# Clearing, loading and turning in the first two tiles of a two-layer FFN kernel

### What is the reference?

```python
# layer 0: a mixing matrix per sample, from a softmax over 8 kernels
att   = softmax(mlp(cond))                          # 128 x 8
agg_w = einsum('bk,koi->boi', att, weight)          # 128 x 32 x 32
mixed = einsum('boi,bih->boh', agg_w, x) + (att @ bias_k)[:, :, None]
logits = mixed @ gate_w.T + expert_bias             # top 1 of 4
x = x + mixed @ W_up.T + lora_of_top1(mixed)        # rank 8
# layer 1: grouped convolution (9 taps, 4 groups), context bias
c = conv1d(x, weight, groups=4, pad=4) + ctx[:, :, None] + bias
x = x + c @ W_base.T + b_base + lora_of_top2(c)     # 8 experts, rank 16
```

### What does the change do?

- GpSimd no longer clears mix_all in one memset; ScalarE clears it in four pieces, two after the softmax's exponential and two after taps_q. The stores into mix_all wait for all four.
- The load of base's second half is issued after the broadcast of the first rows instead of before their readback. The expert bias has its own semaphore, so its reader no longer waits for b_base.
- In tile 1, z(1) is turned by TensorE between the two halves of conv(0), and ScalarE and VectorE split it before they take up conv(0)'s output. VectorE's low_part of the last fill (b_lo) comes after c_lo, and TensorE waits for it only before the second half of the base product.

```diff
--- before.py
+++ after.py
@@ -141,7 +141,7 @@
 
         in_cond, in_mlp = sem("in_cond"), [sem(f"in_mlp{n}") for n in range(3)]
         in_mix, in_bias, in_ctx, in_conv = sem("in_mix"), sem("in_bias"), sem("in_ctx"), sem("in_conv")
-        in_rows, in_b1 = sem("in_rows"), sem("in_b1")
+        in_rows, in_b1, in_ebias = sem("in_rows"), sem("in_b1"), sem("in_ebias")
         in_up, in_base = [sem("in_up0"), sem("in_up1")], [sem("in_base0"), sem("in_base1")]
         in_small0, in_a1, in_fside, in_gate = sem("in_small0"), sem("in_a1"), sem("in_fside"), sem("in_gate")
         x_in = [sem("x_in0"), sem("x_in1")]
@@ -324,12 +324,12 @@
 
             sp.wait_ge(aggb_ready, 1)
             sp.dma_start(rows_dram.rearrange("(b o) -> b o", b=B), agg_b[:]).then_inc(rows_out, 16)
-            load_base(1)
             sp.wait_ge(rows_out, 16)
             sp.dma_start(rows[:, 0:EARLY], rows_dram[0:EARLY].partition_broadcast(P)).then_inc(rows_in[0], 16)
+            load_base(1)
             load_x(1, 1)
             sp.dma_start(g1_raw[:], w_gate).then_inc(in_gate, 16)
-            sp.dma_start(ebias_s[:], ebias.partition_broadcast(P)).then_inc(in_rows, 16)
+            sp.dma_start(ebias_s[:], ebias.partition_broadcast(P)).then_inc(in_ebias, 16)
             for g in range(GP):
                 sp.dma_start(fside_s[:, g:g + 1], fside.rearrange("(g o a) -> g o a", g=GP, a=1)[g].unsqueeze(0)
                              .to_broadcast([NP, CG, 1])).then_inc(in_fside, 16)
@@ -358,7 +358,7 @@
                     sp.dma_start(rows[:, cols], rows_dram[cols].partition_broadcast(P)).then_inc(rows_in[1], 16)
                 if isinstance(i, int) and i == 2:
                     sp.wait_ge(mixb_out, 16)
-                    sp.wait_ge(mix_zero, 1)
+                    sp.wait_ge(mix_zero, 4)
                     for s in range(SPT):
                         rows_s = slice(s * C, (s + 1) * C)
                         sp.dma_start(mix_all[rows_s, :, rows_s],
@@ -389,7 +389,6 @@
             pool.iota(iota_e[:], [[1, E0], [0, R0]], base=0, channel_multiplier=0,
                       allow_small_or_imprecise_dtypes=True).then_inc(consts_ready, 1)
             pool.memset(x1s[:], 0.0).then_inc(consts_ready, 1)
-            pool.memset(mix_all[:], 0.0).then_inc(mix_zero, 1)
 
             def make_prod(t):
 
@@ -453,7 +452,7 @@
                         pool.tensor_tensor(xq_lo[:, gp], xq[:, gp], xq_hi[:, gp], ALU.subtract)\
                             .then_inc(xqlo_done, 1)
                     if isinstance(i, int) and i == 1:
-                        pool.wait_ge(in_rows, 32)
+                        pool.wait_ge(in_rows, 16)
                     if once(i + 1):
                         pool.wait_ge(x_in[1 - par], (i + par) * 8 + 16)
                     pool.wait_ge(x1_done, 2 * i)
@@ -538,6 +537,15 @@
             act.wait_ge(att_step, 3)
             act.wait_ge(table_loaded, 2)
             act.activation(ex[:], lg[:], ACT.Exp, bias=negm[:, 0:1], accum_out=exsum[:, 0:1]).then_inc(exp_done, 1)
+
+            def clear_mix(part):
+
+                rows_s = slice(part * NT // 4, (part + 1) * NT // 4)
+                act.activation(mix_all[:, rows_s].rearrange("p t o -> p (t o)"),
+                               ident[:, 0:1].to_broadcast([P, NT // 4 * P]), ACT.Copy, scale=0.0).then_inc(mix_zero, 1)
+
+            clear_mix(0)
+            clear_mix(1)
             for n in range(LB_FILL):
                 high_part(n)
             y_high(0)
@@ -549,6 +557,8 @@
             for g in range(GP):
                 act.activation(taps_q[:, :, g], windows, ACT.Copy, scale=parity_of[:, g:g + 1])\
                     .then_inc(taps_ready, 1)
+            clear_mix(2)
+            clear_mix(3)
 
             def body(i, par):
                 if isinstance(i, int) and i == 1:
@@ -573,9 +583,11 @@
 
                     act.wait_ge(ht_done, i - 1)
                     act.activation(hT_hi[:], ps_turn[:, 0, 0:P], ACT.Copy).then_inc(hthi_done, 1)
+                if isinstance(i, int) and i == 1:
+                    z_high(i)
                 if once(i - 1):
                     conv_out(i - 1)
-                if once(i):
+                if once(i) and not (isinstance(i, int) and i == 1):
                     z_high(i)
                 if isinstance(i, int) and i == 0:
                     high_part(NF1)
@@ -713,7 +725,7 @@
             mix_sums(1, 1)
             mix_blocks(1, 0)
             mix_blocks(1, 1)
-            dve.wait_ge(in_rows, 32)
+            dve.wait_ge(in_ebias, 16)
 
             def turned_low(t):
 
@@ -845,10 +857,12 @@
                     dve.wait_ge(consts_ready, 1)
                     dve.wait_ge(fill_lo, NF2 + 1)
                     dve.tensor_copy(slots, iota8[:]).then_inc(slots_ready, 1)
+                if isinstance(i, int) and i == 1:
+                    z_low(i)
                 if once(i - 1):
                     conv_sum(i - 1)
                     turn_c(i - 1, 0)
-                if once(i):
+                if once(i) and not (isinstance(i, int) and i == 1):
                     z_low(i)
                 if once(i - 1):
                     turn_c(i - 1, 1)
@@ -856,8 +870,6 @@
                     x1_sum(i, par)
                 if isinstance(i, int) and i == 0:
                     low_part(NF1)
-                if isinstance(i, int) and i == 1:
-                    low_part(NF2 + 2)
                 if once(i - 2):
                     out_sum(i, par, 0)
                 if once(i - 1):
@@ -866,6 +878,8 @@
                     for gp in range(GP):
                         dve.tensor_tensor(chunk_major(c_lo, gp), turned(gp), chunk_major(c_hi, gp), ALU.subtract)\
                             .then_inc(clo_done, 1)
+                if isinstance(i, int) and i == 1:
+                    low_part(NF2 + 2)
                 if once(i - 2):
                     out_sum(i, par, 1)
                 if once(i + 1):
@@ -1065,15 +1079,16 @@
                     if last and once(i - 2):
                         turn_hw(i - 2)
                     conv(i - 1, 0, turn_hw if once(i - 2) and not last else None)
+                    if isinstance(i, int) and i == 1:
+                        pe.wait_ge(fill_lo, NF - 1)
+                        turn_z(1)
                     conv(i - 1, 1)
                 elif last:
                     turn_hw(i - 2)
                 if once(i):
-                    if isinstance(i, int) and i == 1:
-                        pe.wait_ge(fill_lo, NF - 1)
-                    if isinstance(i, int) and i < 2:
+                    if isinstance(i, int) and i == 0:
                         turn_z(i)
-                    else:
+                    elif not isinstance(i, int) or i > 1:
                         up_half(i, 0, slice(0, HALF), up_done, turn_z)
                     if isinstance(i, int) and i == 0:
                         make_ctx()
@@ -1097,11 +1112,12 @@
                     fill(NF1 + 2)
                     turn_taps()
                 if isinstance(i, int) and i == 1:
-                    pe.wait_ge(fill_lo, NF)
                     pe.wait_ge(slots_ready, 1)
                 if once(i - 1):
 
                     for j, width, done in ((0, L1W, basegate_done), (1, HALF, base_done)):
+                        if isinstance(i, int) and i == 1 and j == 1:
+                            pe.wait_ge(fill_lo, NF)
                         after(pe, out_done, (i - 2) * 2 + 1 + j)
                         for q in range(NQ):
                             if j == 0 and q == 0:
```

### Where does the old version spend its time?

How to read it: one execution, slowest core, us unless ns; L and a number is a source line. 1 busy time by engine, 2 the same in 40 slices (tenths; PEclk the granted TensorE clock), 3 DMA queues, 4 the chain that set the end, 5 groups by cost and what they waited for, 6 DMA issues and landing times.

```text
span 367.2 us, 9140 instructions
## 1 busy us (share of the span) xinstructions
PE 347.5 (95%) x2593; PEld 340.9 (93%) x2593; DVE 241.3 (66%) x981; ACT 135.7 (37%) x410; POOL 200.4 (55%) x229
## 2 busy tenths in 40 slices
PE   2878799999999999999999999999999999999975
PEld 1768789999999999999999999999999999999974
DVE  4657788666667666666667667666666766766653
ACT  4244434333343333434333333343433333344330
POOL 8485556555545556665445545666544555566430
PEclk9989999999999999999999999999999999999999
DMA  7744349443323333333433333234433333232221
GB/s 158 191 130 100 59 156 177 120 89 86 86 58 57 79 78 74 85 86 86 86 75 68 57 81 75 76 86 86 86 86 76 63 59 81 75 77 58 60 59 59
DMA packets 54301, 31.98 MB, mean 87 GB/s; under 512 B 43868, under 2 KB 44300, under 8 KB 54288
## 3 DMA queue, kind: packets, MB, share of 16 engines
q1 hardware_dynamic: 39632, 27.68, 31.1%
q10 hardware_dynamic: 14416, 3.73, 7.2%
q0 software_dynamic: 240, 0.41, 0.4%
HBM read 14.35 MB, written 8.93 MB: 63 GB/s over the span
## 4 chain that ended last, share of the span: by engine, by line
PE 85%; DMA 4%; DVE 3%; POOL 2%; issue 2%; SPq 1%; ACT 1%; ACTq 0%; DVEq 0%; POOLq 0%
PE ps_base L1110 20%; PE ps_up L943 17%; PE ps_base L1115 10%; PE ps_up L948 8%; PE ps_mix L1005 7%; PE ps_mix L965 6%; PE ps_conv L965 6%; PE ps_base L1090 6%; PE ps_up L990 2%; DMA bbase_s<-in_L_ffn_b_base 2%; DMA wmix_s<-in_L_cond_weight 1%; PE ps_turn L974 1%; PE ps_turn L982 1%; DMA xq<-x1s 1%; DVE x1s L733 0%
## 5 line engine op out<-in xcount | busy, mean ns | idle before, releaser
L474 POOL TENSOR_TENSOR y_lo<-y,y_hi 128x512 fp32r<-128x512 f32 x30 | 38.7, 1291 | 116.4 <-ACT y_hi L536 116.4
L1110 PE MATMUL ps_base<-base_hi,c_hi 128*128 128x392 f32 (+1 forms) x256 | 78.1, 322 | 2.7 <-ACT c_hi L590 1.3
L1110 PE MATMUL ps_base<-base_lo,c_hi 128*128 128x392 f32 (+1 forms) x256 | 75.3, 311 | 0.0
L943 PE MATMUL ps_up<-up_hi,y_hi 128*128 128x292 f32 (+1 forms) x256 | 71.9, 303 | 1.9 <-DVE up_lo L630 1.9
L943 PE MATMUL ps_up<-up_lo,y_hi 128*128 128x292 f32 (+1 forms) x256 | 69.6, 293 | 0.0
L453 POOL TENSOR_TENSOR xq_lo<-xq,xq_hi 128x260 fp32r<-128x260 f32 x64 | 47.6, 744 | 25.8 <-ACT xq_hi L518 25.8
L462 POOL TENSOR_TENSOR x1b<-x1s,bbase_s 128x256 f32<-128x256 f32 x64 | 56.7, 912 | 0.0
L943 PEld LDWEIGHTS ps_up<-up_hi,y_hi 128*128 128x128 f32 x256 | 49.1, 192 | 3.0 <-DVE up_lo L630 2.2
L1110 PEld LDWEIGHTS ps_base<-base_hi,c_hi 128*128 128x128 f32 x256 | 48.2, 188 | 3.4 <-DVE ot L768 2.2
L943 PEld LDWEIGHTS ps_up<-up_lo,y_hi 128*128 128x128 f32 x256 | 49.0, 192 | 0.0
L1115 PE MATMUL ps_base<-base_hi,c_lo 128*128 128x392 f32 (+1 forms) x256 | 48.5, 311 | 0.0
(11 more groups left out here) (181 smaller groups left out, 656.6 us busy)
## 6 DMA issues: line engine op xcount, KB each, us to landing
xt<-in_x SPq DMA_DIRECT2D x32, 256.0 KB, 2.7
out_x<-ot SPq DMA_DIRECT2D x32, 256.0 KB, 2.0
xq<-x1s SPq DMA_DIRECT2D x160, 32.5 KB, 2.1
xq<-x1s ACTq DMA_DIRECT2D x96, 32.5 KB, 2.2
rows<-agg_rows SPq DMA_DIRECT2D x2, 597.0 KB, 4.7
wbase_raw<-in_L_ffn_W_base SPq DMA_DIRECT2D x2, 512.0 KB, 5.7
rows<-agg_rows SPq DMA_DIRECT2D x1, 598.0 KB, 4.5
wup_raw<-in_L_ffn_W_up ACTq DMA_DIRECT2D x2, 256.0 KB, 6.2
```

Of the source, the lines that this page charges most:

```text
L474: pool.tensor_tensor(y_lo[:], y32[:], y_hi[:], ALU.subtract).then_inc(ylo_done, 1)
L943: pe.matmul(into, y_hi[:, k], w[:, k, cols], start=(k == 0 and w is up_hi), stop=False, skip_group_check=True)
L1110: pe.matmul(ps_base[:, j, 0:width], c_hi[:, q], w[:, q, j, 0:width], start=(q == 0 and w is base_hi), stop=False, skip_group_check=True)
```

### What were the times without the change?

| what | us |
|---|---|
| median of 3 runs | 371.08 (368.75 to 371.11) |
| the profiled execution's own time | 368.96 |
| span of the profile | 367.2 |
| TensorE matmuls busy | 347.5 (95%) |
| VectorE busy | 241.3 (66%) |
| GpSimd busy | 200.4 (55%) |
| ScalarE busy | 135.7 (37%) |

### Did it help?

Run time stayed within half a per cent, down by 0.45%.

The changed kernel takes 367.83 us (median of 17 runs, 366.45 to 369.63). The kernel before, measured beside it, takes 368.97 us (median of 17 runs, 367.54 to 371.11). The ratio is 0.9955, 95% interval 0.9933 to 0.9977: faster by 0.2 to 0.7%, which is 0.8 to 2.5 us; the two medians lie 1.14 us apart. Ratios leave out the few runs of the kernel before that fell in a slower state (432 us and more) and are not quotients of the medians printed beside them. The profiled execution took 369.63 us, with a span of 367.8, at the upper end of those runs, so lengths of spans are not compared here, only what happens inside them.

What follows compares the result with a forecast made beforehand. TensorE, without notable idle time from 48 us, was taken as the bound, so early gains last. Front terms of 3.1 us together and 1.2 in tile 1 summed to 4.3: 371.08 to 366.8, forecast 366.5, range 363.6 to 369.0.

Steps and rivals of the forecast that it cites:

- The first term: At the front: without GpSimd's memset, VectorE's copy to wmix_rep ends near 7.4 and the softmax moves too: 2.1 us.
- The second term: At the front: with the rows sent before base's second half, y(0) no longer waits for them: 0.98 us.
- The clock: TensorE from 20 to 25 us, granted 0.72: a shorter wait may give a little back, forecast 366.5 us.
- The feared loss: Base's second half lands late; GpSimd's reordering, xtp(0) and the fills stall by 5 us, and the time ends at 372 us.

### Why the range held and the sum did not

The forecast was 366.5 us, from a sum of 4.3 us off 371.08. Measured were 367.83 us, with a gain of 0.8 to 2.5 us. The time fell inside the range, but of the three terms of the sum only one arrived. The outcome held likeliest, faster by over 1% (0.64), did not come; the gain is 0.2 to 0.7%.

**The main cause of the measured gain** is the tile-1 part: z(1) turned inside conv(0), and base's product no longer waiting for b_lo. Done alone it took 367.04 us against 369.11, ratio 0.9953 (0.9933 to 0.9973), as much as the whole change (0.9955). The forecast put it at 1.2 us, the distance from c_hi's end (40.72) to base's start (41.89). The trace shows 41.89 against 40.52, 1.37 us, with z(0) turned at 26.27 in both: the product now starts 0.14 us behind c_hi instead of 1.17, and c_hi itself was ready 0.34 us sooner. This step held. How much of it comes from the early z(1) and how much from the later b_lo was not measured apart.

**The first term, 2.1 us for the copy freed from the memset, failed at its second half.** That the memset held the copy was right: wmix_rep took 0.68 us instead of 2.81 and the softmax came 1.95 us earlier. The Trainium skill, "SBUF — State Buffer", section "Terms", describes a port pair that VectorE and GpSimd arbitrate for, where "the loser fully blocks"; the 2.81 us that ended 0.54 us behind the memset agree. The failed step is the next one: the forecast carried the softmax's 2.1 us over to y(0) and z(0) in full. y(0) needs the bias rows, which go through DRAM, and that store, issued 1.95 us earlier (10.85 instead of 12.80), landed at 14.56 instead of 14.38. Base's first half, 512 KB issued at 6.73, landed at 14.3. With that load moved behind the rows, the store landed in 2.32 us instead of 3.71; issued from ScalarE's queue instead, it took 3.81. So the load in flight held it, and its place in a queue did not. The Trainium skill, "DMA: Bandwidth & Descriptors", section "Queues, rings and completion order", says that a DMA's semaphore increment lands only after every earlier write of the same DMA engine, across its queues. The traces show an earlier delay, which that order of completions does not explain: the store's own packets were late. Issued at 10.85 from ScalarE's queue, the store moved its first packet at 12.80 and its last at 14.06, as base's last packets moved too. In the kernel before, issued as the load was ending, all its packets moved from 13.66 to 13.88; with the load moved behind the rows, from 11.69 to 12.13. The row that could have warned was in the profile before: base's first half landed at 6.41 + 7.8 = 14.2, and the store at 14.38.

**The second term, 0.98 us from sending the rows ahead of base's second half, was zero.** The rows took 4.8 us with base's second half ahead of them and 4.46 with it behind, and 4.46 to 5.48 in the four kernels that sent it behind. A load issued right behind still slows them: held until the rows had landed, it let them land in 3.44 us, and with GpSimd's load moved away too in 3.13.

**The clock had the wrong sign.** The forecast hoped for a shorter wait ahead of tile 0's up product. TensorE finished the turns of W_up earlier and waited for the same y(0), 2.97 us instead of 1.94, and the granted clock from 20 to 25 us was 0.50 instead of 0.72. From the up product's start to z(0)'s turn it took 5.65 us, against 5.52 before and 4.58 in the execution with the tile-1 part alone, which ran there at 1.00. So the 0.13 us that y(0) did gain was gone when z(0) was turned, at 26.27 in both traces. Single executions vary here, but all runs together say the same. The mean granted clock of a run was 0.988 to 1.000 in the kernel before (median 0.995) and 0.995 to 1.000 with the tile-1 part alone; it was 0.988 to 0.991 with the front part alone, and 0.986 to 0.999 in the whole change (median 0.992). The front part alone (ScalarE's clears, base's second half later, the bias's own semaphore) measured 1.0030 (1.0006 to 1.0054): no gain, and some cost. Whether it costs anything inside the whole change stays open, since the times of the whole and of the tile-1 part alone cannot be told apart.

**The bias's own semaphore had no term in the sum.** It did end a wait: before, VectorE waited 1.83 us for b_base and took up tile 0's gate at 24.50; after, it waited for TensorE alone and took it up at 24.01. With TensorE at 0.50 of its clock, z(0) was turned no sooner.

**The feared loss did not come.** Base's second half landed at 14.94 + 7.4 = 22.3 us and GpSimd waited 0.54 us for it, with no effect on z(0). The last two clears ended at 25.67, ahead of z(0)'s copy at 26.59: they fit, as forecast, though later than forecast.

**The starting point was high.** 371.08 was the median of 3 runs; the median of 17 is 368.97. The sum of 4.3 from there would be 364.7, below the fastest measured run (366.45). That the forecast landed near the result is luck: the 2.1 us too much at the start made up for most of the two terms that did not arrive.

### What carries over to other kernels?

When a chain is to be pulled forward, follow it through its DMAs: a small store can be held by what is already in flight, and its short time in the profile before may only mean that it was issued when the big load was ending. Compare the landing of every large load with the landing of the small transfer on the chain. Moving a transfer ahead in the order of issue was worth little here while the next large load followed at once; holding that load shortened it. An engine that finishes early and then waits for the same event has gained nothing, and TensorE's clock can be lower afterwards: with the front part alone every run had a mean granted clock of 0.988 to 0.991.

### What did the runs show of the hardware?

- ScalarE wrote 128x1024 zeros in 0.99 us a piece (1.98 for two), 3.97 us for all of mix_all, while the memset on GpSimd took 3.54; the difference was whom it held up: VectorE's copy took 2.13 us longer beside the memset.
- The store of 16 KB landed some time after its last packet: 0.5 us in the kernel before, 0.6 in the changed kernel (13.97 to 14.56), 1.03 with base's first half moved. In the changed kernel no byte moved between 14 and 15 us, as this row shows (the last columns are granted clock, DMA share, GB/s), so that last stretch was no transfer.

```profile
14.00:15.00 1.00, 1.00 (x7) 1.00 (x6) 1.00 (x3) 0.68 (x2) 1.00 (x2) 1.00 0.00 0
```

- The length of TensorE's wait alone does not set its clock: after 2.66 us of waiting it ran at 1.00 (base's first half moved), after 2.97 at 0.50 (the change), after 2.45 at 0.50 (the loads behind the rows held), after 1.94 at 0.72 (before). Over the 17 runs of the changed kernel the mean granted clock went from 0.986, in the two slowest (369.63 and 369.59 us), to 0.999, in the fastest (366.45 us). What decides it is not shown.
